# Order of two pieces of VectorE work at the end of a first-half batch

## What was changed

In a batch of phase A other than the last of the phase, the four additions of the second attention product are issued on VectorE ahead of the statistics of the next other tile and the update of the running maximum, instead of behind them. Nothing is added or left out. In the last batch of phase A and in phase B the order is as it was. The three ends of batches 0, 1 and 2 are therefore the only places that differ.

```diff
-                if ph == "A" and not last_a:
-                    tile_stats(b + 1, ph, "other0", is_last)
-                    largest(b)
                 if last_a:
                     ternary_sum()
                     quantise()
                     scales()
                 add_out(b, ph, "attn1")
+                if ph == "A" and not last_a:
+                    tile_stats(b + 1, ph, "other0", is_last)
+                    largest(b)
```

## What the kernel has to compute

```python
xn = _layernorm(x, axis=-1)
x = x + _L0_attn_ref(xn, ...) + _L0_ffn_ref(xn, ...)
# attention: k = exp(min(xm @ Wk.T, 60)); v = xm @ Wv.T; r = xm @ Wr.T
#   wkv, sum_k: decayed sums over time of k*v and of k; out = sigmoid(r)*wkv/sum_k @ Wo.T
# feed-forward: xn normalised again, xq = clip(xn*128/gamma), gamma = max|xn| over ALL of x,
#   y = (xq @ w_q) * (gamma*beta/128), w_q = round(weight/beta) in {-1, 0, 1}
```

## Where the time went without the edit

| | |
|---|---|
| median of 3 runs | 905.37 us (903.38 to 907.18) |
| the profiled execution's own time | 904.54 us |
| its span | 902.7 us |
| TensorE matmul (PE) busy | 875.9 us, 97% |
| VectorE (DVE) busy | 768.4 us, 85% |
| ScalarE (ACT) busy | 509.3 us, 56% |
| GpSimd (POOL) busy | 207.3 us, 23% |
| chain that ended last | PE 69%, DVE 17%, issue 6%, ACT 4%, DMA 3% |

### Profiler output for the unedited kernel

The page is one execution under the profiler, slowest core; times in us unless marked ns, Lnnn a source line. Parts: engine busy times, 40 slices in busy tenths (PEclk is TensorE's granted clock), DMA queues, the critical chain, the costliest instruction groups (busy, mean ns, idle before and its releaser), DMA issues.

```text
span 902.7 us, 12790 instructions
## 1 busy us (share of the span) xinstructions
PE 875.9 (97%) x3984; PEld 715.6 (79%) x3984; DVE 768.4 (85%) x1282; ACT 509.3 (56%) x830; POOL 207.3 (23%) x242
## 2 busy tenths in 40 slices
PE   3989999999999999999999999999999999999998
PEld 2778878788777877788888888888888888888886
DVE  6998998989898988989897897878878878789684
ACT  4584757657574757657554554554636536355441
POOL 5552334143252334140020120110201103012000
PEclk9899999999999999999999999999999999999999
DMA  8222415042422415045442345234441542334211
GB/s 279 106 82 84 150 39 194 13 152 71 151 81 76 157 46 186 12 151 167 160 153 100 121 152 186 77 121 139 147 146 70 171 139 94 134 110 140 94 48 46
DMA packets 59841, 107.13 MB, mean 119 GB/s; under 512 B 7712, under 2 KB 7712, under 8 KB 59808
## 3 DMA queue, kind: packets, MB, share of 16 engines
q1 hardware_dynamic: 59808, 106.73, 35.0%
HBM read 64.76 MB, written 41.96 MB: 118 GB/s over the span
## 4 chain that ended last, share of the span: by engine, by line
PE 69%; DVE 17%; issue 6%; ACT 4%; DMA 3%; POOL 0%; DVEq 0%; SPq 0%; ACTq 0%; POOLq 0%
PE kvr L504 13%; PE kvr L506 13%; PE kvr L505 13%; PE out_banks L543 6%; PE out_banks L545 6%; PE out_banks L525 5%; PE out_banks L522 5%; PE out_banks L524 5%; DVE scans L966 3%; DVE bn_stats L829 3%; DMA ffn_input<-evacuated 2%; DVE k_and_kv L956 1%; DVE evacuated L885 1%; PE transposed L457 1%; DVE absmax L892 1%
## 5 line engine op out<-in xcount | busy, mean ns | idle before, releaser
L1235 POOL TENSOR_TENSOR evacuated<-normed,mix_over_ffn_row 128x512 f32<-128x512 f32 x28 | 51.3, 1831 | 339.1 <-DVE ffn_lo L909 339.1
L504 PE MATMUL kvr<-xm_hi,wk_hi 128*128 128x512 f32 x256 | 104.1, 407 | 4.0 <-DVE xm_lo L909 4.0
L504 PE MATMUL kvr<-xm_hi,wv_hi 128*128 128x512 f32 x256 | 103.5, 404 | 1.5 <-DVE wv_lo L914 1.3
L504 PE MATMUL kvr<-xm_hi,wr_hi 128*128 128x512 f32 x256 | 103.5, 404 | 0.0
L522 PE MATMUL out_banks<-wo_hi,rwkv_hi 128*128 128x512 f32 x256 | 101.5, 397 | 0.0
L525 PE MATMUL out_banks<-wo_hi,rwkv_lo 128*128 128x512 f32 x256 | 101.3, 396 | 0.0
L524 PE MATMUL out_banks<-wo_lo,rwkv_hi 128*128 128x512 f32 x256 | 101.2, 395 | 0.0
L506 PE MATMUL kvr<-xm_hi,wk_lo 128*128 128x512 f32 x256 | 100.8, 394 | 0.0
L506 PE MATMUL kvr<-xm_hi,wr_lo 128*128 128x512 f32 x256 | 100.6, 393 | 0.0
L506 PE MATMUL kvr<-xm_hi,wv_lo 128*128 128x512 f32 x256 | 100.6, 393 | 0.0
L505 PE MATMUL kvr<-xm_lo,wk_hi 128*128 128x512 f32 x256 | 100.4, 392 | 0.0
(11 more groups left out here) (133 smaller groups left out, 1931.4 us busy)
## 6 DMA issues: line engine op xcount, KB each, us to landing
other<-ffn_input SPq DMA_DIRECT2D x64, 256.0 KB, 5.4
x<-in_x SPq DMA_DIRECT2D x15, 1024.0 KB, 5.8
other<-in_x SPq DMA_DIRECT2D x8, 1024.0 KB, 5.9
ffn_input<-evacuated SPq DMA_DIRECT2D x32, 256.0 KB, 4.7
ffn_input<-parked SPq DMA_DIRECT2D x32, 256.0 KB, 2.2
attn_scratch<-x SPq DMA_DIRECT2D x8, 1024.0 KB, 4.4
parked<-attn_scratch SPq DMA_DIRECT2D x8, 1024.0 KB, 7.3
out<-parked SPq DMA_DIRECT2D x8, 1024.0 KB, 5.2
```

What stands on the lines that cost most here:

```text
L504: nc.tensor.matmul(KVR[:, m, :], hi, XH[t][:, ch, :], start=(ch == 0), stop=False)
L1235: G.tensor_tensor(U[:, n % RING, :], XN[:, ch, :], BC[:, :], ALU.mult).then_inc(pool_v, 1)
```

## Timing with the edit

About level: a run takes 0.31% less time than it did.

| | before | after |
|---|---|---|
| median | 904.61 us (9 runs, 902.89 to 907.18) | 901.50 us (9 runs, 900.38 to 903.55) |
| ratio after to before | | 0.9969, 95% interval 0.9959 to 0.9979 |
| span of the profiled execution | 902.7 us | 898.6 us |
| chain that ended last | PE 69%, DVE 17% | PE 83%, DVE 10% |

The kernel became faster by about 2.8 us (1.9 to 3.7 by the interval). The two profiled spans differ by 4.1 us, but 0.85 us of that stands ahead of the change: slot 0 of batch 1 starts at 128.12 us before and at 127.27 after, and the change reaches TensorE only behind it.

A forecast was written before the change was run, and what follows sets the result against it. TensorE, busy 97% of the span, was taken to bound the kernel. Three waits of 0.75 to 1.1 us, taken as 2.5 us, off 905.37 us gave 902.9 us, range 901.0 to 905.0 us.

The forecast's parts named there:

- three waits, at the ends of batches 0, 1 and 2: TensorE at slot 1, waiting for VectorE's additions: three times 0.75 to 1.1 us, taken as 2.5 us off.
- What moves back: Mean and variance of the other tile on VectorE, about 2.4 us later; some 1.5 us of slack remain before ScalarE.
- The rival that ScalarE would wait for it: ScalarE waits for later scale and shift, 2 us in three batches: about 909 us; slower by over 0.5%: 0.06.
- VectorE was to lose a few tenths of a us waiting for the fourth output bank: VectorE's last addition waits until about 128.3 us; the same work ends at about 132.5 instead of 132.2 us.
- the one wait that the change touches: TensorE at slot 1, which needs the fourth output bank: idle 0.76 us, three times, 2.2 us by the matmul rows.
- the waits left on TensorE following its own progress: TensorE, nearly full after the change: its remaining waits follow its own progress, so the 2.5 us gain lasts to the end.

## Review

### Why the forecast time held, and which step of it missed

**The size was right, in part by luck.** 902.9 us was forecast, 2.5 us less than before; measured are 901.50 us, a ratio of 0.9969 (0.9959 to 0.9979), by which about 2.8 us less. The forecast was three waits, at the ends of batches 0, 1 and 2, of 0.75 to 1.1 us each: TensorE stood idle at slot 1 of the next batch (its second group of transposes) for VectorE's additions of the attention product. The pitch of a batch (slot 0 of one batch to slot 0 of the next) fell from 101.35 to 100.22 us, 1.13 us and so just above that upper bound. Only 0.92 us of it came at slot 1, which starts 3.20 instead of 4.12 us after slot 0; the idle time printed in the row (0.76 us) was less than what the wait cost by starts. The other 0.2 us came at slot 8 (the first group of transposes of the batch's own second tile), which the forecast did not have.

**What moves back was harmless, as forecast.** The statistics of the next other tile came later, but the shift that GpSimd forms from them was ready 1.25 to 1.5 us ahead of ScalarE's use of it. The rival that ScalarE would wait for it did not come at any of the three places. One smaller step of the forecast was off: VectorE was to lose a few tenths of a us waiting for the fourth output bank. By the forecast's own rows the first three additions, 0.62 us each from 126.73, end at 128.59, behind the end of that bank's last product at 128.28. No wait came, and VectorE ended the same work 4.06 us after slot 0 instead of 4.07.

**The step that missed is that slot 1's wait is "the one wait that the change touches", with the waits left on TensorE following its own progress.** The additions released two paths, not one. The second runs through the transfer queue: behind the additions it stores tile x1, waits about 4.3 us for that store, reloads x1, and only then stores the next batch's first feed-forward slot out of a ring of four buffers. That store has to land before ScalarE may reuse ring buffer 0 for slot 4; own1's statistics on VectorE (own1 is the batch's own second tile), its normalisation on GpSimd and TensorE's slot 8 follow. In the kernel before, this chain was level with TensorE's own pace and showed only as 0.20 us of idle time at slot 8. The change brought forward the additions, and so both paths.

**The main cause of the gain, then, is that the additions end 3.0 us earlier after slot 0 (1.07 us instead of 4.07) and open slot 1 and the ring store together.** Either one alone gives next to nothing. With the additions early but slot 1 held until the maximum was updated, the kernel took 903.78 us (0.9984 to 1.0002 of before). With slot 1 early but the store of x1, and all that queues behind it, held as late as before, it took 905.07 us (0.9993 to 1.0015), and TensorE waited 1.34 us at slot 8, where the kernel before waited 0.76 us at slot 1 and 0.20 at slot 8. With the second projection moved ahead of slot 1 in the old kernel, so that TensorE had no wait there, it took 904.41 us (0.9996 to 1.0016). Adding to these last two only two ring stores issued ahead of the wait for x1's store gave 901.79 and 900.52 us, pitch 100.2. The first of these has x1's store and reload as late as before, the second has VectorE's old order; so the reload of x1 and the order of VectorE's work are ruled out as causes in themselves.

**The forecast would have failed on a sister of this change.** Taking away slot 1's wait while the additions stay late would have been priced the same, at 2.5 us; moving the second projection ahead of slot 1 did just that and gained nothing (904.41 us). That the forecast held here is luck to this extent: the change happened to act upstream of both paths.

### What to carry to other kernels

Ask what else the released event starts before you price a wait: follow every reader of the semaphore, transfer queues first, to where it meets the bottleneck again. A path that is level with the pace leaves hardly any idle time in the profile (here 0.20 us at slot 8 and none on ScalarE), and becomes the limit once the visible wait alone is taken away (1.34 us). A program that lets its transfer queue wait for one transfer's completion (here 4.3 us for the store of x1) delays all that it issues there later, so issue small stores that free a ring ahead of such a wait. Compare runs by distances between starts on the bottleneck engine (slot 0 of one batch to slot 0 of the next): this pitch resolved 1.1 us in 100 where single executions scatter by 4 us.

### What the runs showed of the hardware

Some instructions of VectorE and GpSimd that ran at the same time took longer than the same ones elsewhere. GpSimd's normalisation of the other tile in batch 1 took 1.70 us in the kernel before, where no scan of VectorE (its recurrence over time) ran beside it, and 2.52 us after the change, where the first scan lies wholly beside it. With TensorE's slot 1 held back until the maximum was updated, the scans came behind it and it took 1.54 us. Of the two scans the first took 1.25 us beside the normalisation and 1.22 before; the second, which starts beside its end, took 1.65 us after and 1.20 before. The Trainium skill, "GPSIMD Engine Reference", section "Key points", says that GpSimd shares its interfaces to the on-chip memory with VectorE and that the two contend when VectorE reads two inputs there or runs in a two-port mode. The longer normalisation (2.52 us) and the longer second scan (1.65 us) agree with it, the first scan (1.25 us) hardly shows it, and no run here separates that cause from others. It cost no time here: TensorE's slot 4, which transposes that tile, shows no wait.

How long a store of 256 KB took to land differed with what was issued ahead of it. The first ring store of batch 1, issued 0.4 us behind the 1 MB reload of x1, took 6.3 us in the kernel before; with the ring stores put ahead of the wait for x1's store, and so issued 0.4 us behind that 1 MB store, it took 4.5 us. The fourth ring store of the changed kernel, issued at 139.1 us, 6.4 us behind that reload, took 2.2 us.
